# A sort with its second operands copied into PSUM by ScalarE a block ahead

**Profile.** How to read it: one execution, slowest core, us unless ns; L and a number is a source line. 1 busy time by engine, 2 the same in 40 slices (tenths; PEclk the granted TensorE clock), 3 DMA queues, 4 the chain that set the end, 5 groups by cost and what they waited for, 6 DMA issues and landing times.

```text
span 6115.7 us, 113774 instructions
## 1 busy us (share of the span) xinstructions
PE 4378.7 (72%) x27879; PEld 2814.0 (46%) x27879; DVE 4650.4 (76%) x10241; ACT 2561.5 (42%) x6354; POOL 3570.1 (58%) x3639
## 2 busy tenths in 40 slices
PE   5799999999999999999999923444444444444444
PEld 4555555555555555555555513333333333333333
DVE  3488888888888888888888856667676676666675
ACT  3666776766767666776676730000000000000000
POOL 0255655555556555655555526666666666666665
PEclk8999999999999999999999955555555555555555
DMA  8533333333333333333333332222222222222221
GB/s 215 189 75 77 76 77 77 76 76 75 77 77 76 77 77 76 77 77 75 77 77 76 77 117 44 46 45 49 46 46 48 46 46 45 45 45 49 46 45 34
DMA packets 324280, 435.67 MB, mean 71 GB/s; under 512 B 132852, under 2 KB 204756, under 8 KB 323068
## 3 DMA queue, kind: packets, MB, share of 16 engines
q0 software_dynamic: 122512, 173.81, 16.1%
q1 hardware_dynamic: 188284, 250.00, 14.0%
q10 hardware_dynamic: 13296, 9.92, 0.9%
HBM read 362.45 MB, written 70.96 MB: 71 GB/s over the span
## 4 chain that ended last, share of the span: by engine, by line
DVE 37%; PE 28%; issue 16%; another core or an unknown queue 13%; ACT 3%; DVEq 1%; DMA 1%; ACTq 0%; POOL 0%; SPq 0%; POOLq 0%
DVE work L1333 7%; PE ps_beta L1932 6%; PE ps_hidden L1885 6%; PE ps_hidden L1886 6%; DVE dots L1761 4%; PE ps_sum L1951 3%; DVE centered L1640 3%; DVE work L1755 3%; DVE table_sb L1640 3%; PE ps_beta L1940 3%; DVE work L1800 2%; DVE work L1794 2%; DVE equal L1787 2%; DVE parts L1354 2%
## 5 line engine op out<-in xcount | busy, mean ns | idle before, releaser
L786 POOL DMA_INDIRECT ends<-split_table,parts x1612 | 1584.0, 983 | 1528.1 <-issue 1389.1
L1885 PE MATMUL ps_hidden<-ends_parts,w_high 128*128 128x512 f32 x2418 | 1081.7, 447 | 122.0 <-ACT ends_hot L976 43.4
L839 POOL DMA_INDIRECT work<-src_table,parts x808 | 803.5, 994 | 616.3 <-DVE work L1800 313.9
L1333 DVE TENSOR_TENSOR work<-work,ps_hidden 128x512 f32<-128x512 f32 x1612 | 1103.2, 684 | 47.5 <-ACT work L923 35.3
L923 ACT ACTIVATE work<-ps_hidden 128x512 f32<-128x512 f32 x1612 | 945.8, 599 | 175.5 <-PE ps_hidden L1886 138.5
L839 POOL DMA_INDIRECT ends<-src_table,parts x804 | 811.8, 1010 | 313.2 <-issue 235.6
L1886 PE MATMUL ps_hidden<-ends_hot,window 128*128 128x512 f32 x2418 | 955.5, 395 | 19.3 <-issue 18.9
L2138 PE MATMUL ps_beta<-work,equal 128*128 128x128 f32 x1616 | 414.1, 437 | 750.1 <-DVE work L1800 568.2
L1126 ACT ACTIVATE ps_alpha<-dots 128x8 f32<-128x8 f32 x403 | 72.1, 179 | 1860.7 <-DVE dots L1761 1169.7
L1932 PE MATMUL ps_beta<-work,msg_w_sb 128*64 128x512 f32 x3224 | 817.5, 615 | 12.9 <-DVE work L1333 1.5
L1885 PEld LDWEIGHTS ps_hidden<-ends_parts,w_high 128*128 128x128 f32 x2418 | 454.1, 188 | 670.5 <-DVE work L1333 337.4
(11 more groups left out here) (220 smaller groups left out, 6663.7 us busy)
## 6 DMA issues: line engine op xcount, KB each, us to landing
window<-window_table SPq DMA_DIRECT2D x403, 192.5 KB
parts<-in_edge_attr SPq DMA_DIRECT2D x101, 512.0 KB
dst_rows_sb<-in_dst_rows SPq DMA_DIRECT2D x403, 128.0 KB
ends<-split_table,parts POOLq DMA_INDIRECT x1612
window_table<-parts SPq DMA_DIRECT2D x49, 386.0 KB
sums<-key_rows POOLq DMA_DIRECT2D x403, 32.6 KB
work<-src_table,parts POOLq DMA_INDIRECT x808
ends<-src_table,parts POOLq DMA_INDIRECT x804
```

The source lines that it names most:

```text
L786: pool.indirect_dma_start(out=ends[m][:, t, :], out_offset=None, in_=split_table, in_offset=bass.IndirectOffsetOnAxis(ap=src_all[:, b * T ...
L839: pool.indirect_dma_start(out=ends1_windows[m][:, t, :], out_offset=None, in_=src_table, in_offset=bass.IndirectOffsetOnAxis(ap=src_all[:, ...
L1333: nc.vector.tensor_tensor(hidden[k][:, :], scaled[k % NL][:, :], ps_hidden[k % NL][:, :], ALU.max).then_inc(hidden_ready, 1)
L1885: nc.tensor.matmul(o, w1_high[:, k * P:(k + 1) * P], ends_parts[j][:, :], start=True, stop=False)
```

**Old kernel.**

| what | value |
| --- | --- |
| time, median of 3 runs | 6124.49 us (6113.8 to 6125.74) |
| the profiled execution's time, and its span | 6118.34 us, 6115.7 us |
| VectorE busy in the span | 4650.4 us (76%) |
| GpSimd busy in the span | 3570.1 us (58%) |
| ScalarE busy in the span | 2561.5 us (42%) |
| TensorE busy in the span | 4378.7 us (72%) |

**Task.**

```python
h = jnp.maximum(_layernorm(x, axis=-1), 0.0)
x = x + _L0_gnn_ref(h, edge_index, node_vec, ...)        # attention heads, segment sums
h = jnp.maximum(_layernorm(x, axis=-1), 0.0)
# second layer, over all edges:
pa = jax.nn.sigmoid(review_feat @ prob_w.T)
ra = jax.nn.sigmoid(review_feat @ review_score_w.T)
rf = review_feat @ review_w.T
h_src = weight[src_idx]
m = (h_src * pa + rf * (ra * attn[:, None])) * cj[src_idx]
x = x + jax.ops.segment_sum(m, dst_idx, num_segments=ci.shape[0]) * ci
```

**Change tried.** ScalarE copies the second operand of every pair of a sort step into two PSUM banks, in the block before the step's first half; VectorE then waits for the copies and reads the first operand from SBUF and the second from PSUM. A half that was one instruction over 1024 elements becomes two over 512, because a bank holds 512; the halves that already were two instructions keep their number. Outputs go to SBUF as before. The helpers `pairs` and `pairs_of_way` only move up in the file.

```diff
             def two_halves(d, run, turned, length):
+                copies[b - 1] = (of, d, run, length, steps, moved)
                 for half in range(2):
-                    halves[b + half] = (of, d, run, turned, length, half, steps, moved)
-                return 1 - of, steps + (2 if run is None else 4), b + 2
+                    halves[b + half] = (of, d, run, turned, length, half, steps, 2 * len(copies))
+                return 1 - of, steps + 4, b + 2
...
+        def part_of_pairs(pair, d, g):
+
+            if d == RUN // 2:
+                return [v[:, :, g * B:(g + 1) * B] for v in pair]
+            n = RUN // (4 * d)
+            return [v[:, g * n:(g + 1) * n, :] for v in pair]
...
+        def copied(g, d, run, length):
+
+            if run is None:
+                return turn_banks[g][:, :].rearrange("p (b d) -> p b d", d=min(d, B))
+            return turn_banks[g][:, 0:length // 4].rearrange("p (a b d) -> p a b d", b=run // (2 * d), d=d)
...
+            def copy_seconds(of, d, run, length, steps, moved):
+
+                wait(act, sort_moved, moved)
+                act.wait_ge(sort_step, steps)
+                for g in range(2):
+                    given = part_of_pairs(pairs(of, d), d, g) if run is None else pairs_of_way(of, d, run, g, length)
+                    nc.scalar.activation(copied(g, d, run, length), given[1], ACT.Copy).then_inc(sort_copied, 1)
...
+
+                if b in COPIES_OF:
+                    copy_seconds(*COPIES_OF[b])
...
-            def sort_half(of, d, run, turned, length, half, steps, moved):
-
-                wait(dve, sort_moved, moved)
+            def sort_half(of, d, run, turned, length, half, steps, copies):
+
+                dve.wait_ge(sort_copied, copies)
                 dve.wait_ge(sort_step, steps)
                 if run is None:
-                    order_pairs(pairs(1 - of, d)[half], pairs(of, d), turned, (ALU.min, ALU.max)[half])
+                    for g in range(2):
+                        out = part_of_pairs(pairs(1 - of, d), d, g)[half]
+                        order_pairs(out, (part_of_pairs(pairs(of, d), d, g)[0], copied(g, d, run, length)), turned,
+                                    (ALU.min, ALU.max)[half])
                 else:
-                    out, given = pairs_of_way(1 - of, d, run, half, length), pairs_of_way(of, d, run, half, length)
+                    out = pairs_of_way(1 - of, d, run, half, length)
+                    given = pairs_of_way(of, d, run, half, length)[0], copied(half, d, run, length)
                     order_pairs(out[half], given, turned, ALU.min)
                     order_pairs(out[1 - half], given, turned, ALU.max)
```

More of the change, by code:

```diff
@@ L343, in gnn @@
         x1_stored = sem("x1_stored")
+        sort_copied = sem("sort_copied")
         out_set = sem("out_set")
@@ L483, in sort_plan @@
         def sort_plan():
-            halves, rounds, moves, of, steps, moved, turn, b = {}, {}, {}, 0, 1, 0, 0, SORT_FROM
+            halves, copies, rounds, moves, of, steps, moved, turn, b = {}, {}, {}, {}, 0, 1, 0, 0, SORT_FROM
             def kept(run):
@@ L506, in sort_plan, with pairs, pairs_of_way @@
                         of, steps, b = two_halves(1 << i, run, inward and i == k - RUN_BITS - 1, RUN)
-            return halves, rounds, moves, of, steps, turn, b
-        HALVES, ROUNDS, MOVES, SORTED, SORT_STEPS, TURNS, MIRROR = sort_plan()
+            return halves, copies, rounds, moves, of, steps, turn, b
+        def pairs(a, d):
+            v = runs[a].rearrange("p (b two d) -> p b two d", two=2, d=d)
+            return v[:, :, 0, :], v[:, :, 1, :]
+        def part_of_pairs(pair, d, g):
[3 more added lines that the diff above has]
+            return [v[:, g * n:(g + 1) * n, :] for v in pair]
+        def pairs_of_way(a, d, run, way, length):
+            v = runs[a][:, 0:length].rearrange("p (a way b two d) -> p a way b two d", way=2, b=run // (2 * d), two=2, d=d)
+            return v[:, :, way, :, 0, :], v[:, :, way, :, 1, :]
+        def copied(g, d, run, length):
+            if run is None:
+                return turn_banks[g][:, :].rearrange("p (b d) -> p b d", d=min(d, B))
+            return turn_banks[g][:, 0:length // 4].rearrange("p (a b d) -> p a b d", b=run // (2 * d), d=d)
+        HALVES, COPIES_OF, ROUNDS, MOVES, SORTED, SORT_STEPS, TURNS, MIRROR = sort_plan()
         SETTLE = MIRROR + 5
@@ L1625, in edges1 @@
                                         feat_gate[:, :].unsqueeze(2).broadcast_to([P, T, D]), ALU.mult).then_inc(terms1_step, 1)
[L1627 to L1633, removed]
             def order_pairs(out, of, turned, op):
```

**Estimate beforehand.** GpSimd was taken as not saturated, with VectorE's idle time at the row finish hiding most delays. A 19 us gain less 5 us lost gave 6124 - 14 = 6110 us, range 6040 to 6162.

**Effect.** The kernel now needs 2.3% more time.

| kernel | median us (range, runs) | ratio to before, 95% interval |
| --- | --- | --- |
| before | 6120.02 (6107.72 to 6132.04, 8) | 1 |
| after | 6261.78 (6239.7 to 6281.8, 8) | 1.0229 (1.0210 to 1.0249) |

The change makes the kernel 2.3% slower, 142 us. Runs of the kernel before beside the later experiments had medians of 6106.89 and 6127.43 us, so experiments are compared by their ratios.

A forecast was written before the change was run, and what follows sets the result against it.

The forecast's parts named there:

- The step that halves with both operands in SBUF hold up gathers: Second layer, from about 3.6 ms: about 0.05 us each over some 1,480 gathers, about 75 us of GpSimd time.
- The step that a quarter of the 75 us comes as gain: Second layer's gathers: of about 75 us of GpSimd hold-ups removed, a quarter, 19 us, shortens the kernel.
- The step that VectorE's idle time at the row finish is ended by a remote transfer or something unnamed: Second layer: VectorE stands idle 399.3 us at the row finish, and a gather's delay can pass into that time.
- The step that GpSimd is not what limits: Second layer: 327 gathers in 500 us with the sort, 85 in 130 us after it, both 6.12 us a block.
- The split halves: Sort on VectorE: each 1.22 us half becomes two of 0.684 us, at most 28 us more, 5 us counted as lost.
- The step that ScalarE's copies run ahead on an idle engine: Sort steps: ScalarE's two copies a step run a block ahead, on an engine with much idle time.
- The strongest way to the other side: Row-finish idle time is fixed and copies delay VectorE: all 28 us and some waits show, near 6155 us; slower 0.31.

**Why the prediction was wrong.**

The main cause: with its second operand in PSUM the sort no longer holds up the gathers, and 16 of them run through at an even pace. TensorE's signal that a finished window is ready comes 9.3 us behind its matmul in the mean instead of 5.7, mostly only after the last gather (72 of 80 late signals, against 21 of 55 before), and VectorE stands waiting for it, 663.5 us in all instead of 399.3. Where the second operand lies, by itself, cost about 2%: a form with split halves and no copies took 1.0219 of the time before with the operand from PSUM, 1.0022 with it from SBUF. With a pause of GpSimd once in four blocks the form from PSUM was back at the time of the kernel before (0.9991). So holding GpSimd back gains time here. Not all of it is explained: the same pause made the kernel before faster too (0.9878), and the 1.1% between the two is open.

Point by point:

- The step that halves with both operands in SBUF hold up gathers, about 75 us in all: right, and near in size, as the gathers' busy time fell by 86 us. That VectorE and GpSimd exclude each other here is also what the Trainium skill says ("SBUF — State Buffer", section "SBUF: two separate sides"): a VectorE instruction with two SBUF inputs and a GpSimd one that reads SBUF take one pair of ports as a lock. The traces agree: a gather beside such a half took 2.02 us, and after the change the mean is 0.95 us.
- The step that a quarter of the 75 us comes as gain, 19 us: this step failed, in sign. It took the hold-ups for a cost that lies partly on the path. With them, the late signal mostly got out while gathers were still going: in the kernel before, 25 of the 30 late signals that had a held-up gather between the product and the signal did so, and 4 of the 25 that had none. The operand's move to PSUM, which removes the hold-ups, cost about 2%, some 120 us. That it is the hold-ups, and not VectorE's reading of PSUM as such, rests on this count: no form was run that reads PSUM and keeps the hold-ups.
- The step that VectorE's idle time at the row finish is ended by a remote transfer or something unnamed, and that a gather's delay can pass into it: this failed too, as the row was read as slack. It is the wait that sets the pace, and it depends on the gathers: it ended about 3 us behind the last gather of a stretch in most periods after the change. The prediction never asked which semaphore ended it; its row says "remote" because the signal came too long after the matmul to be joined with it.
- The step that GpSimd is not what limits, because the pace is 6.12 us a block with the sort and without it: the two paces agreed, but the stretch without the sort also had less work for VectorE, so it didn't show what the sort's load does without hold-ups. With the change the same stretch of the sort ran at 6.54 us a block.
- The split halves, at most 28 us of added work, of which a sixth (5 us) shows: with the halves split and nothing else changed, the kernel took 13 us more (0.22%, 0.07 to 0.37).
- The step that ScalarE's copies run ahead on an idle engine: in the change as made they add 0.1%, inside the intervals. It isn't so where the late signal no longer covers them. In a form that made the copies and didn't use them, VectorE waited 110 us for them, and in the changed kernel with the pause 193 us: the copies stand in ScalarE's program behind an instruction that waits for TensorE's signal, 498.3 us in that form.
- The strongest way to the other side, near 6155 us: it counted the split and some waits for copies, which together are the smaller part, and not the changed rhythm of the gathers; so the range ended 100 us short of the measured 6262 us.

**What to carry to other kernels.**

Before an idle time is called slack, name the semaphore that ends it and see what moves with it; "remote" in a trace can be the kernel's own signal, late. Removing a delay on one engine changes when its buffers run out and how its stream runs, and in a loop of engines that wait for one another that can settle into a longer period; try the opposite too, since here one added wait made the kernel before 1.2% faster. And an instruction that is moved to an idle engine joins that engine's order, behind whatever it already waits for.

**What the runs showed of the hardware that was not expected.**

TensorE's signals come late while gathers stream. In the second layer of the kernel before, from 3700 to 5900 us, 236 of the 503 semaphore updates of TensorE in the trace came over 3 us behind the recorded end of their matmul; in the first layer, from 600 to 3000 us, none of 2945 did, with 1612 gathers in that layer too, but spread more thinly (1528 us of idle time stand before them). The signal seems late rather than the work: in the kernel after, the next block's eight matmuls, recorded from 4550.16 to 4552.24 us behind the window's product, raised their semaphore at 4560.95, 0.09 us behind that product's at 4560.85, and 0.09 us is no time for 2 us of matmuls. What holds the signal back, and why it is TensorE's and hardly ScalarE's (of whose updates in that stage none was over 0.1 us late), no run here shows.
